# A new order at the turn and the end of a joint, and three subtractions moved from GpSimd to VectorE

**Trace summary.** One profiled execution on the slowest core, in us unless ns is written; L12 is line 12 of the kernel. 1 busy time (PEld: TensorE's weight loads), 2 busy tenths in 40 slices (PEclk: granted clock), 3 DMA queues, 4 the chain that ended last, 5 costly groups with the idle time before them and its releaser, 6 DMA issues.

```text
span 1266.3 us, 30486 instructions
## 1 busy us (share of the span) xinstructions
PE 1127.9 (89%) x12272; PEld 975.4 (77%) x12464; DVE 962.0 (76%) x2169; ACT 704.0 (56%) x1330; POOL 523.0 (41%) x607
## 2 busy tenths in 40 slices
PE   4659998999999999989999999998999999999775
PEld 2547878788787888878787887878888787879664
DVE  5478689696968879697786969688796968878472
ACT  3645756475575646557564755756475575646320
POOL 2433435444443534444353444425344443535310
PEclk9778999999999999999999999999999999999998
DMA  5010100111110011111000111100111110000000
GB/s 178 19 34 18 35 17 19 35 35 35 35 35 18 19 36 33 34 35 35 17 19 34 35 35 35 35 18 19 34 35 35 34 35 18 3 13 7 2 17 17
DMA packets 27962, 37.99 MB, mean 30 GB/s; under 512 B 1456, under 2 KB 18992, under 8 KB 27824
## 3 DMA queue, kind: packets, MB, share of 16 engines
q1 hardware_dynamic: 27824, 36.05, 8.7%
HBM read 27.66 MB, written 8.39 MB: 28 GB/s over the span
## 4 chain that ended last, share of the span: by engine, by line
PE 52%; DVE 26%; issue 11%; ACT 7%; POOL 4%; DMA 0%; DVEq 0%; POOLq 0%; ACTq 0%
PE b_banks L1107 14%; DVE weights L773 10%; PE a_o L1091 9%; PE a_o L1077 4%; PE b_banks L981 4%; PE b_banks L982 3%; PE b_banks L983 3%; ACT SIGN L474 3%; PE b_banks L1128 3%; PE b_banks L1119 2%; PE a_m L973 2%; ACT y_store L422 2%; DVE stats_b L618 2%; PE b_banks L973 2%; POOL X L369 2%
## 5 line engine op out<-in xcount | busy, mean ns | idle before, releaser
L474 ACT ACTIVATE SIGN<-a_g,NEGR 128x512 int8<-128x512 f32 x512 | 309.7, 695 | 20.4 <-PE a_g L1052 18.3
L1107 PEld LDWEIGHTS b_banks<-V,weights 128*128 128x128 f32 x2048 | 237.2, 192 | 3.7 <-issue 1.2
L1107 PE MATMUL b_banks<-V,weights 128*128 128x129 f32 x2048 | 239.1, 275 | 0.9 <-DVE V L744 0.9
L1091 PE MATMUL a_o<-v_store,HIGH 128*128 128x66 bf16 x2048 | 205.8, 194 | 7.4 <-DVE HIGH L756 7.3
L1091 PE MATMUL a_o<-rest_store,HIGH 128*128 128x66 bf16 x2048 | 205.4, 194 | 0.0
L1091 PE MATMUL a_o<-LOW,HIGH 128*128 128x66 bf16 x2048 | 205.0, 194 | 0.0
L1091 PEld LDWEIGHTS a_o<-LOW,HIGH 128*128 128x128 fp8e4 x2048 | 192.2, 97 | 0.0
L1091 PEld LDWEIGHTS a_o<-rest_store,HIGH 128*128 128x128 fp8e4 x2048 | 192.0, 97 | 0.0
L1091 PEld LDWEIGHTS a_o<-v_store,HIGH 128*128 128x128 fp8e4 x2048 | 191.0, 97 | 0.0
L773 DVE SCALAR_TENSOR_TENSOR weights<-b_banks,SC_b,MASK 128x512 f32<-128x512 f32 x256 | 173.9, 740 | 0.3 <-PE b_banks L1052 0.3
L756 DVE TENSOR_TENSOR HIGH<-SIGN,MASKT 128x512 int32<-128x512 int32 x128 | 120.9, 944 | 40.2 <-ACT SIGN L474 40.2
(11 more groups left out here) (167 smaller groups left out, 2450.4 us busy)
## 6 DMA issues: line engine op xcount, KB each, us to landing
ADJ<-in_adj_dram SPq DMA_DIRECT2D x16, 1024.0 KB, 5.5
X<-in_x_dram SPq DMA_DIRECT2D x16, 512.0 KB, 3.9
out_dram<-OUT SPq DMA_DIRECT2D x16, 512.0 KB, 3.0
V<-in_L_gnn_W_dram SPq DMA_DIRECT2D x2, 512.0 KB, 8.3
WP<-in_L_gnn_W_proj_dram SPq DMA_DIRECT2D x1, 256.0 KB
weights<-in_L_gnn_W_att_dram SPq DMA_DIRECT2D x1, 256.0 KB
weights<-in_L_gnn_att_dst_dram SPq DMA_DIRECT2D x1, 256.0 KB, 8.9
weights<-in_L_gnn_att_src_dram SPq DMA_DIRECT2D x1, 256.0 KB, 8.8
```

Source lines behind the costliest of these rows:

```text
L474: ins = act.activation(SIGN[h % 2][:, b, :], a_g.t[:], ACT.Sign, bias=NEGR[:, b, h:h + 1])
L1091: ins = pe.matmul(bk.t[:, at:at + 2 * C0], HIGH[h % 2][:, j, b * P:(b + 1) * P].bitcast(F8), PARTS[k][:, j, h], start=(j == 0 and k == 0), ...
L1107: ins = pe.matmul(bk.t[:, at:at + F1 + 1], W[(p + h) % 2][:, j, b * P:(b + 1) * P], V1[:, j, h, :], start=(j == 0), stop=(j == NB - 1))
```

**Starting point.**

- time, median of 3 runs: 1269.23 us (1267.04 to 1272.43)
- profiled execution: time, span: 1268.12 us, 1266.3 us
- mean granted TensorE clock: 0.977 of full speed
- TensorE matmul (PE) busy: 1127.9 us, 89%
- VectorE (DVE) busy: 962.0 us, 76%
- ScalarE (ACT) busy: 704.0 us, 56%
- GpSimd (POOL) busy: 523.0 us, 41%
- chain that ended last: PE 52%, DVE 26%, issue 11%, ACT 7%, POOL 4%

**Reference program.**

```
h = relu(layernorm(x));  x = x + gnn0(h, adj)
h = relu(layernorm(x));  x = x + gnn1(adj, h)

gnn0: xp = h @ W_proj, cut into 8 heads xh
      s[i,j] = leaky_relu(a_src[i] + a_dst[j] + b),  masked where adj[i,j] == 0
      out = relu(softmax_j(s) @ xh)
gnn1: h = elu(gat(h, W1, 4 heads, concat))      # mask is adj or the diagonal
      h = gat(h, W2, 1 head, mean)
gat:  xl = x @ W;  e[s,d] = leaky_relu(asrc[s] + adst[d]), masked
      out[d] = sum_s softmax_s(e)[s,d] * xl[s]  + bias
```

**Patch.** Low parts: those of heads 0 to 2 are made by VectorE, one head later than the ELU of that head (in the loop's steps 2 and 3 and behind the loop); that of head 3 stays on GpSimd. The turn: TensorE spreads the second head's gate ahead of block one's first sums, and VectorE makes the second head's weights ahead of the third AND and of the statistics; the test for lonely nodes comes earlier. The end: on TensorE the last transpose_y comes behind the sixth head's sums of block one, the eighth head's sums come ahead of project2, and the entry's projections are spread out between the steps of the last layer's gate. On ScalarE and VectorE the steps that go with these are moved likewise; the second half of block one's outputs comes ahead of the last layer's gate on VectorE.

```diff
--- before.py
+++ after.py
@@ -330,10 +330,7 @@
 
             def elu_low(n, h):
 
-                if h == H1 - 1:
-                    pool.wait_ge(b_m.free.sem, b_m.free.after(n, 3 + h))
-                else:
-                    pool.wait_ge(s_eh.sem, s_eh.after(n, h + 1))
+                pool.wait_ge(b_m.free.sem, b_m.free.after(n, 3 + h))
                 pool.tensor_tensor(GT[1][:, h, :], EL[h % 2], GT[0][:, h, :].bitcast(F32), ALU.subtract).then_inc(s_gt.sem, 1)
 
             def rest(n):
@@ -391,8 +388,6 @@
                 for h in range(H1):
                     if A:
                         combine(na, h + 1)
-                    if Bt and h >= 1:
-                        elu_low(nb, h - 1)
                 if A:
                     x1(na, pa, 0)
                 if Bt:
@@ -539,21 +534,19 @@
                         normalize("a", nx, X[px], (2, 3))
                 if NX:
                     h_transposed("a", nx, 0, a_m, 1)
+                if NX:
+                    h_transposed("a", nx, 1, a_m, 2)
                 if Bt:
                     elu_exp(nb, 3)
-                if NX:
-                    h_transposed("a", nx, 1, a_m, 2)
-                if A:
+                if A:
+                    signs(na, 7)
                     head_sums(na, 5)
-                    signs(na, 7)
                     head_sums(na, 6)
+                    head_sums(na, 7)
                 if NX:
                     row_exps("a", nx, a_m, 3)
                 if Bt:
                     column_exps(nb)
-                if A:
-                    head_sums(na, 7)
-                if Bt:
                     for b in (3, 0, 1, 2):
                         values2(nb, b)
                 if NX:
@@ -726,6 +719,11 @@
                     dve.scalar_tensor_tensor(GT[0][:, h, :], b_m.t[:], b1c[:, h:h + 1], e, ALU.add, ALU.max)
                 dve.scalar_tensor_tensor(e, b_m.t[:], b1c[:, h:h + 1], e, ALU.add, ALU.max).then_inc(b_m.free.sem, 1)
 
+            def elu_low(n, h):
+
+                dve.wait_ge(s_eh.sem, s_eh.after(n, h + 1))
+                dve.tensor_tensor(GT[1][:, h, :], EL[h % 2], GT[0][:, h, :].bitcast(F32), ALU.subtract).then_inc(s_gt.sem, 1)
+
             def h_low(n, k, bk):
 
                 dve.wait_ge(s_hth.sem, s_hth.after(n, k + 1))
@@ -858,20 +856,22 @@
                     weights_b(nb, pb, 0)
                 if A:
                     weights_a(na, 1)
+                    lonely(na)
                 if Bt:
                     values1(nb, 2)
                     values1(nb, 3)
-                if A:
-                    lonely(na)
+                    weights_b(nb, pb, 1)
+                if A:
+                    weights_a(na, 2)
                 if NX:
                     dve.wait_ge(x_in[px].sem, x_in[px].after(nx, 16 - 8 * px))
                     statistics("a", nx, X[px])
-                if A:
-                    weights_a(na, 2)
                 for h in range(H1):
                     if Bt:
-                        if h + 1 < H1:
+                        if 1 < h + 1 < H1:
                             weights_b(nb, pb, h + 1)
+                        if h >= 2:
+                            elu_low(nb, h - 2)
                         if h >= 1:
                             elu(nb, h - 1)
                         outputs1(nb, h)
@@ -886,16 +886,19 @@
                 if A:
                     outputs0(na, 0)
                 if Bt:
+                    elu_low(nb, 2)
                     elu(nb, 3)
+                if A:
+                    weights_a(na, 7)
                 if NX:
                     if not started(nx):
                         fold("a", 0)
                         fold("a", 1)
                     bounds("a", nx, a_m, 3)
-                if A:
-                    weights_a(na, 7)
                 if NX:
                     mask(nx)
+                if A:
+                    outputs0(na, 1)
                 if Bt:
                     top_c(nb)
                     differences_c(nb)
@@ -904,7 +907,6 @@
                 if Bt:
                     weights_b(nb, pb, H1)
                 if A:
-                    outputs0(na, 1)
                     dve.wait_ge(s_x1.sem, s_x1.after(na, 2))
                     statistics("b", na, X1[pa])
                 if NX:
@@ -1154,34 +1156,36 @@
                 if Bt:
                     project1(nb, 2)
                     project1(nb, 3)
+                if Bt:
+                    spread_b(nb, 1)
                 if A:
                     spread_a(na, 2)
                     sums0(na, 0)
                     sums0(na, 1)
                 for h in range(H1):
-                    if Bt:
+                    if Bt and h:
                         if h + 1 < H1:
                             spread_b(nb, h + 1)
-                        if h:
-                            transpose_y(nb, h - 1)
+                        transpose_y(nb, h - 1)
                     if A:
                         spread_a(na, h + 3)
                     if NX and h == H1 - 1:
                         transpose_h("a", nx, 0, a_m, 0)
                     if Bt:
                         sums1(nb, pb, h)
-                    if Bt and h == H1 - 1:
-                        transpose_y(nb, h)
                     if NX and h == H1 - 1:
                         transpose_h("a", nx, 1, a_m, 1)
                     if A and h == H1 - 1:
                         spread_a(na, 7)
                     if A:
                         sums0(na, h + 2)
+                    if Bt and h == H1 - 1:
+                        transpose_y(nb, h)
                 if NX:
                     score_rows("a", nx, a_m, 2)
                 if A:
                     sums0(na, 6)
+                    sums0(na, 7)
                 if Bt:
                     pe.wait_ge(s_gt.sem, s_gt.after(nb, H1))
                     if not started(nb):
@@ -1190,15 +1194,17 @@
                         project2(nb, b)
                 if NX:
                     transpose_scalars("a", nx, a_m, 3, a_m, 3)
+                if NX:
+                    project0(nx, 0)
                 if Bt:
                     spread_top_c(nb)
-                if A:
-                    sums0(na, 7)
+                if NX:
+                    project0(nx, 1)
                 if Bt:
                     spread_gate_c(nb)
                 if NX:
-                    for b in range(NB):
-                        project0(nx, b)
+                    project0(nx, 2)
+                    project0(nx, 3)
                     transpose_mask(nx)
                 if Bt:
                     sums2(nb, pb, (0, 1))
```

**Effect.** The edit saved 2.5% of the run time.

The changed kernel takes 1235.82 us in the median (1234.78 to 1239.34, 4 runs) beside 1268.13 us of the kernel before (1265.21 to 1272.43, 4 runs): ratio 0.9747, 95% interval 0.9712 to 0.9783, 32.3 us less. The forecast was 1247 us, between 1233 and 1262.

What follows compares the result with a forecast made beforehand. TensorE was taken to bound the joint, with only its 4.34 us idle time to win. 1.2 + 1.1 - 0.7 = 1.6 us a joint, times 14 is 22 us: 1269 - 22 = 1247 us, between 1233 and 1262.

Steps and rivals of the forecast that it cites:

- the turn: Where TensorE idles 1.46 us a joint: second head's weights ahead of the statistics give about 1.2 us back.
- the wait behind the last head: Column transposes and sixth head's sums ahead of transpose_y, so TensorE no longer waits for Y: about 1.1 us a joint.
- a longer wait ahead of the last weights: Behind the second projection TensorE loses the eighth head's sums as filler: perhaps 0.7 us a joint lost.
- The subtractions: Three on VectorE: 2.0 us come in, about 1.3 us of stretched ANDs may go; 0 taken for the path.
- The strongest way to a slower kernel: VectorE ends last in the heads, subtractions add 3 x 0.68 us a joint, order gives nothing: 1298 us; slower 0.07.

**Why the time came out at 1235.8 us, and where the prediction was wrong.**

The forecast was 1247 us (1233 to 1262), and the kernel took 1235.8 us, 0.9747 of before. That TensorE bounds the joint, and that only its idle time can be won, held: per joint it was busy for 68.9 us before and 68.7 after, and its idle time fell from 4.3 to 2.1 us. How that idle time would fall was foreseen only in part.

**The main cause: GpSimd no longer holds up VectorE at the turn.** The forecast gave the turn 1.2 us a joint, because the second head's weights would stand ahead of the statistics. It gave 1.65 us, and that reason was wrong: VectorE's steps ahead of the first head's output are the same in both kernels, only in another order, so that the forecast came as near as it did by luck. In the kernel before, a statistics step of 128x4 elements took 2.24 us, because it ended only with a GpSimd operation of 2.35 us that began just before it; in the changed kernel it takes 0.17 us. GpSimd's operation is released by VectorE's test for lonely nodes (those without an edge), which now comes earlier, so that it runs beside the weights, which read PSUM and keep their 2.71 us. With the lonely test alone put back in the changed kernel, the step took 2.26 us again and the kernel 1265.7 us, all of the gain lost; 1.68 us a joint of that, 23.5 us in fourteen, are the wait that came back, two joints in which GpSimd held up another step of VectorE made 3.9 us, and a longer last joint 2.6. With the whole turn put back it took 1258.4 us, so the turn is worth 22.6 us; why this is 7.3 us less than the lonely test alone cost, at the same regular joint, is not explained. With the lonely test alone moved in the kernel before it took 1256.8 us beside 1267.5: about half of the turn's gain a joint (0.82 of 1.65 us), as the first statistics step was still held, for 1.90 us.

The Trainium skill, page "SBUF — State Buffer", section "Who interferes with whom", states that a VectorE instruction with two inputs in SBUF contends with a GpSimd instruction that reads SBUF, and that with at most one SBUF input, outside the two-port modes, VectorE does not contend. The Trainium skill, page "SBUF — State Buffer", section "SBUF: two separate sides", states that the one which starts first keeps the shared ports for all of its length. The trace agrees: the small held step ends with GpSimd's operation (at 638.45 and 638.43 us of the trace), the larger AND 0.56 us behind it, and the weights, with one input in PSUM, are not held. An ELU step with one input, in SBUF, was held as well when the subtractions alone were moved (1.49 us instead of 0.42); no run shows whether it ran in a two-port mode.

**Between the first output and the last layer's sums: 0.4 us forecast, none came.** The forecast was 1.1 us from taking the wait behind the last head away, less 0.7 us for a longer wait ahead of the last weights. Both were mis-sized. The 1.30 us wait for the last head's output did go, but three others came in the heads and behind them: 0.11 us for the third head's output, 0.3 us for a copy of ScalarE and 0.5 us for the eighth head's AND, whose sums now stand ahead of project2. The wait ahead of the last layer's sums, for their weights, is 0.25 us where 0.7 was forecast, and that for the gate fell by 0.14. From the transposes of the first output to the last layer's sums TensorE took 38.00 us before and 38.07 after: its idle time there fell by 0.27 us, but the same matmuls took 0.34 us longer, and why is open.

**Behind them: not in the sum, 0.80 us came.** The second half of block one's outputs now comes ahead of the gate on VectorE, so the layer norm that hangs on it is ready when TensorE wants it: the 0.5 us wait of before is gone, and the last sums and what follows take 14.84 instead of 15.64 us. The other 0.3 us are not idle time, and no run tells where they come from. With this one step put back behind the last weights, TensorE waited 1.8 us for the normalized rows and the kernel took 1267.8 us, 32.0 us more. The step was in the diff; the forecast left it out of the sum.

**The subtractions: 0 forecast, and their worth hangs on the order.** Alone in the old order they made the kernel slower, 1275.7 us (1.0062, 1.0039 to 1.0085; 0.53 us a joint). In the new order, putting them back on GpSimd cost 10.9 us (1246.7 us; 0.77 us a joint). In both cases what the trace shows at the wait is not their own length (0.68 us on VectorE) but which operation then meets which. With all of them on GpSimd the eighth head's AND comes 0.18 us behind the start of one and takes 1.64 us; in the changed kernel it comes 0.16 us ahead of it and takes 0.68. VectorE's total did not rise with them (58.3 and 58.0 us a joint).

**The sum.** Per joint 1.6 us were forecast and 2.38 came: 1.65 from the turn, none from the middle, 0.80 behind. The 0.45 us of turn that were missing and the 0.80 left out, less the middle's 0.4, make 12 us in fourteen joints; by 11 us the time beat the forecast. That the joints alone come so near the measured 32.3 us is luck: four joints of the kernel before were longer than the rest, by 6.8 us together, and the fill, the last joint and the drain of the changed kernel took 6.5 us more, and neither was foreseen. The prices of the steps put back (22.6 us for the turn, 10.9 for the subtractions, 32.0 for the outputs) add up to twice the gain, so they are not shares of it: each is the price in an order that was made for the others. The strongest way to a slower kernel, that VectorE ends last in the heads, did not come about with the new order.

Left open: the drain, from the last copy of block two's scores to the end, took 62.2 us and 59.3 before, at a granted clock of 0.85 and 0.91 in the mean, with more time at the lower of the two levels (1.2 GHz); why was not tried. The end's order on TensorE was not tried by itself. Nor was it tried whether GpSimd's operations can be placed so that no step of VectorE is held.

```profile
1206.98:1266.30 59.32, 38.90 (x245) 33.90 (x245) 30.38 (x67) 7.08 (x14) 7.48 (x5) 0.91 0.05 18
...
1170.50:1232.70 62.20, 42.12 (x245) 36.82 (x245) 32.24 (x70) 7.07 (x14) 3.65 (x2) 0.85 0.05 18
```

These are the windows of the drain, of before and of after (the columns are length, busy time of PE, PEld, DVE, ACT and POOL, granted clock, DMA share and GB/s).

**What to carry to other kernels.**

When a tiny step of VectorE shows a length that has nothing to do with its size, look at what GpSimd does at that moment: if both ends coincide, the step is held, and so is all that stands behind it in VectorE's list. The cure can be to move the 0.16 us step that releases GpSimd's operation, so that it runs beside steps that read PSUM. And value a moved operation by whom it will meet in the new order, not by its own length: here the same three subtractions cost about 8 us in one order and saved 11 in the other.

**What the runs showed of the hardware that was not expected.**

In these traces a held step of VectorE lasted at least until GpSimd's operation ended, however small it was: 128x4 elements took 2.24 us (0.17 when not held), and an AND of 128x512 took 2.77 us (0.68 when not held) beside an operation of 2.39 us. Which side was held went with a start earlier by 0.16 to 0.18 us: the AND took 0.68 us and GpSimd's subtraction 1.65 where the AND was first, and 1.64 and 1.27 us where the subtraction was. And where GpSimd's operation is released by the landing of a store, the meeting varied from joint to joint: the four long joints of the kernel before (74.4 to 75.4 us among joints of 73.2) and two of 74.4 and 74.5 us among joints of 72.5, in the run with the lonely test put back, came with such a meeting.
